# Turning 19 sets of context rows and weights in the three drain turns: 9, 9, 1 against 7, 6, 6

## The edit

The sets that each place of the three drain turns takes now come from a table. The sets per place were 3, 3, 3 / 3, 3, 3 / 1, 0, 0. They are 3, 3, 1 / 2, 2, 2 / 3, 3, 0.

```diff
         BANKS = 3
         PLAIN_JOBS = 3
+        JOBS_UP_TO = [0, 3, 6, 7, 9, 11, 13, 16, 19, 19]
...
-            at = BANKS * (3 * (i.off - ITEMS) + part)
-            each = BANKS
-            return range(min(at, len(turn_jobs)), min(at + each, len(turn_jobs)))
+            k = 3 * (i.off - ITEMS) + part
+            return range(min(JOBS_UP_TO[k], len(turn_jobs)), min(JOBS_UP_TO[k + 1], len(turn_jobs)))
```

## What the kernel has to compute

```python
for i in range(DEPTH):                       # 6: the attention
    xn = _layernorm(x, ln1_w[i], ln1_b[i])
    q, k, v = heads(xn @ wq[i]), heads(xn @ wk[i]), heads(xn @ wv[i])
    context = einsum('bhnd,bhne->bhde', softmax(k, axis=-2), v)
    x = merged(einsum('bhnd,bhde->bhne', softmax(q, axis=-1), context)) @ wo[i] + bo[i] + x
    hdn = leaky(_layernorm(x, ln2_w[i], ln2_b[i]) @ w1[i])
    x = hdn @ w2[i] + x
...
qp = q @ Wq.T                                # the cross attention
scores = einsum('bld,bmd->blm', qp, kv)
mem = take_along_axis(kv, argmax(scores)[..., None], axis=1)
mk, mv = split(mem @ Wkv.T)
out = softmax(qh @ mk.T * scale) @ mv @ Wc.T
...
h = silu(flat @ wg.T) * (flat @ wu.T)        # the experts, each with its own wg, wu, wd
acc = acc + w[:, None] * (h @ wd.T)
```

## The kernel as it stood

| | |
|---|---|
| time, median of 3 runs | 1124.37 us (1121.79 to 1124.91) |
| the profiled execution's own time | 1124.7 us |
| its span | 1123.0 us |
| TensorE busy | 1063.9 us (95%) |
| VectorE busy | 865.3 us (77%) |
| GpSimd busy | 749.6 us (67%) |
| ScalarE busy | 684.2 us (61%) |
| chain that ended last | PE 85%, DVE 8%, ACT 2%, POOL 2%, issue 2% |
| granted TensorE clock, mean of the run | 0.991 |

### One profiled run, no edit

The page is one execution under the profiler, slowest core; times in us unless marked ns, Lnnn a source line. Parts: engine busy times, 40 slices in busy tenths (PEclk is TensorE's granted clock), DMA queues, the critical chain, the costliest instruction groups (busy, mean ns, idle before and its releaser), DMA issues.

```text
span 1123.0 us, 22562 instructions
## 1 busy us (share of the span) xinstructions
PE 1063.9 (95%) x7032; PEld 923.4 (82%) x7032; DVE 865.3 (77%) x2622; ACT 684.2 (61%) x1285; POOL 749.6 (67%) x811
## 2 busy tenths in 40 slices
PE   4899999999999999999999978888899999999997
PEld 4799999998999999999999866666678787877885
DVE  3788878887777887888777868988777777677776
ACT  3566666666666666666665645555666566656654
POOL 5778877887777887788777623453366566556664
PEclk8999999999999999999999989999999999999999
DMA  8400010010001000000000011212133333333432
GB/s 243 119 1 1 1 30 1 1 30 3 1 1 29 1 1 1 29 1 2 1 1 2 24 34 31 55 30 55 59 98 118 129 116 123 115 119 108 130 112 74
DMA packets 44587, 57.06 MB, mean 51 GB/s; under 512 B 6904, under 2 KB 21184, under 8 KB 44480
## 3 DMA queue, kind: packets, MB, share of 16 engines
q1 hardware_dynamic: 44480, 55.74, 16.8%
HBM read 46.80 MB, written 2.62 MB: 44 GB/s over the span
## 4 chain that ended last, share of the span: by engine, by line
PE 85%; DVE 8%; ACT 2%; POOL 2%; issue 2%; DMA 1%; SPq 0%; DVEq 0%; POOLq 0%; ACTq 0%
PE bank L1823 16%; PE bank L1647 15%; PE bank L1649 14%; PE bank L1648 14%; PE bank L1642 5%; PE bank L1810 4%; PE bank L1796 4%; PE bank L1844 2%; PE bank L1788 2%; DVE hmax L1425 1%; PE bank L1869 1%; POOL gated L896 1%; PE bank L1882 1%; PE bank L1718 1%; PE bank L1865 1%
## 5 line engine op out<-in xcount | busy, mean ns | idle before, releaser
L896 POOL TENSOR_TENSOR gated<-silu,spread 128x512 f32<-128x512 f32 x128 | 165.0, 1291 | 122.7 <-ACT silu L1155 91.7
L746 POOL TENSOR_TENSOR y_lo<-y,y_hi 128x512 fp32r<-128x512 f32 x96 | 122.5, 1276 | 128.5 <-ACT y_hi L954 128.5
L1823 PE MATMUL bank<-w,hid 128*128 128x128 f32 x1536 | 189.3, 277 | 1.2 <-DVE hid L1218 0.6
L1823 PEld LDWEIGHTS bank<-w,hid 128*128 128x128 f32 x1536 | 181.3, 194 | 2.4 <-DVE hid L1218 1.2
L961 ACT ACTIVATE leaky<-bank 128x512 f32<-128x512 f32 x192 | 114.8, 598 | 96.7 <-PE bank L1649 89.4
L1553 DVE TENSOR_TENSOR eh_lo<-bank,eh_hi 128x512 fp32r<-128x512 f32 x136 | 93.5, 687 | 64.8 <-ACT eh_hi L1145 64.2
L1218 DVE TENSOR_TENSOR hid<-bank,leaky 128x512 f32<-128x512 f32 x192 | 129.9, 679 | 3.1 <-ACT leaky L961 2.6
L1145 ACT ACTIVATE eh_hi<-bank 128x512 fp32r<-128x512 f32 x136 | 81.3, 598 | 73.5 <-DVE bank L1598 71.5
L952 ACT ACTIVATE y<-bank,ln_cols 128x512 f32<-128x512 f32 x96 | 75.2, 783 | 78.1 <-PE bank L1642 76.7
L1647 PE MATMUL bank<-y_hi,w_hi 128*128 128x512 f32 x240 | 103.7, 432 | 8.2 <-POOL y_lo L746 4.3
L1155 ACT ACTIVATE silu<-bank 128x512 f32<-128x512 f32 x136 | 81.1, 596 | 39.1 <-PE bank L1649 37.3
(11 more groups left out here) (261 smaller groups left out, 3018.3 us busy)
## 6 DMA issues: line engine op xcount, KB each, us to landing
spread<-comb_rows SPq DMA_DIRECT2D x256, 128.0 KB, 2.9
q_stack<-qp_hi SPq DMA_DIRECT2D x64, 64.0 KB, 2.0
q_stack<-qp_lo SPq DMA_DIRECT2D x32, 64.0 KB, 2.0
out_x<-final SPq DMA_DIRECT2D x7, 256.0 KB, 3.2
w_in<-in_L_attn_w SPq DMA_DIRECT2D x6, 256.0 KB, 2.6
w<-in_L_attn_w SPq DMA_DIRECT2D x6, 256.0 KB, 3.4
X<-in_x SPq DMA_DIRECT2D x3, 256.0 KB, 3.8
ctx_rows<-in_ctx SPq DMA_DIRECT2D x1, 512.0 KB, 11.1
```

Source lines behind the costliest of these rows:

```text
L746: pool.tensor_tensor(lo[:], y[:], hi[:].bitcast(F32), ALU.subtract).then_inc(s_lo, 1)
L896: pool.tensor_tensor(gated[:, at, :], silu[:, at, :], spread[:, p % SPREADS, :], ALU.mult).then_inc(mx["gated"], 1)
L1823: ins = pe.matmul(res_ps[:, t, :], hid[:, c, t * P:(t + 1) * P], w_2[par(n3)][:, c, :], start=(c == 0), stop=(c == FC - 1))
```

## Forecast, written ahead of the run

TensorE was taken as the chain of waits almost throughout the last three attention turns, with VectorE's subtractions paid in turn three. Sums were -0.3 us with clock kept, +2 to +3.5 us with a fall; forecast 1126.0 us, range 1122.6 to 1128.8.

## On the chip

Change in run time: +0.35%.

The kernel became slower: 1128.22 us median of 11 executions (1125.22 to 1129.62) against 1124.31 us of before (11 executions), a ratio of 1.0035 with a 95% interval of 1.0020 to 1.0051. The same kernel was timed again in the experiments, with 1.0012 (1.0001 to 1.0022). So the sign is firm and the size is not: 1 to 4 us, and the spread has to be explained too. The profiled execution of after took 1128.22 us, its span is 1126.5 us.

A forecast was written before the change was run, and what follows sets the result against it.

The forecast's parts named there:

- Within 0.3%: Whole kernel: time within 0.3% of before, chance 0.67; faster by over 0.3% had 0.10.
- the case that had 0.23: Whole kernel: the changed kernel is slower, by more than 0.3%; chance 0.23.
- the forecast's two sums: Whole kernel: -0.3 us if the 12 transposes keep the clock up, +2 to +3.5 us if it falls.
- turn two starts 0.5 us earlier, and the first scores do not move: Turn one to two: five fewer transposes, about 0.11 us each; first scores still wait for GpSimd's context copy.
- the projection of turn two moves by about 0.2 us: Turn two: little of the 0.5 us survives; the down projection at 636.75 us moves by about 0.2 us.
- the first hidden block of turn three comes 0.55 us forward: End of turn two: VectorE subtracts two sets, one short, not three in 1.47 us; keys and block come 0.55 us forward.
- the 12 transposes of sets 14 to 16 fit into the hole ahead of it: Turn three: the transposes fit into TensorE's 2.2 us wait for the first hidden block.
- three subtractions between hidden blocks two and three: Turn three, VectorE: about 2.0 us of subtractions there; hidden blocks end near 651.5 us instead of 651.15.
- three more and the product: Turn three: three more subtractions, about 1.0 us, then log-max ending near 653.4; last down projection 2.2 us later.
- the new hole, some 3 us: TensorE before the log-max: the hole should make the clock fall too, perhaps slightly later; +2 to +3.5 us.

## Afterwards

### Why the prediction was right on the side and in its range, and wrong on turn two

The main cause of the slower time is the log-max product in turn three, the last of the three drain turns. It stands ahead of the attention's last down projection in TensorE's program and may run only when the last of the 19 sets has been subtracted on VectorE. With 9, 9 and 1 sets the last one was a single small set, subtracted at 648.54 us while TensorE worked on the last hidden blocks, and the product ran at 649.58, ahead of the projection at 651.20. With 7, 6 and 6 the last three subtractions come behind the last hidden block on VectorE. TensorE stood still for 1.84 us, the last 0.95 of them with the hidden blocks complete, and then the product itself ran on the path.

The numbers that show it: with 12 unused transposes put into TensorE's idle time of turn two, the changed kernel took 1127.97 us, 1.0039 (1.0025 to 1.0052) of before. With the same transposes and the product moved behind the projection it took 1124.42 us, 1.0000 (0.9987 to 1.0014). With nothing changed but the product's place it took 1123.56 us, 0.9997 (0.9980 to 1.0014), where the changed kernel had 1.0035 (1.0020 to 1.0051) and, timed again, 1.0012 (1.0001 to 1.0022). The same move was not tried in the kernel before; that it would gain nothing there is argued from its trace, where the product ends ahead of the last hidden block.

Point by point, with times counted from the last residual addition that both kernels reach by the same program. The changed kernel has two traces, and three of its variants have the same sets in every turn: product moved, TensorE's idle time of turn two filled, and both together.

- The forecast was 1126.0 us, with 1122.6 to 1128.8 as its range; 1128.2 and, timed again, 1126.0 us were measured. "Within 0.3%" was called the likeliest case, with 0.67. The first timing came out at 0.35%, in the case that had 0.23, and the second at 0.12%. The 1126.0 is not added up from steps: it lies between the forecast's two sums, -0.3 us if the clock holds and +2 to +3.5 us if it falls.
- Forecast: turn two starts 0.5 us earlier, and the first scores do not move. Right: turn two started 0.54 us earlier and the scores 0.02 us later.
- Forecast: the projection of turn two moves by about 0.2 us. This step failed. It came 0.16 us earlier in the three variants, where the clock did not fall in turn two, but 1.4 and 1.2 us later in the two traces of the changed kernel. I had read TensorE's wait ahead of the scores as harmless, since its end does not move. It grew from 0.35 to 1.67 us, and behind it the granted clock fell from 1.00 to 0.50, which is 2.4 to 1.2 GHz; the matmuls of the next hidden blocks took 0.63 us, not 0.40. In these two traces a wait that costs nothing by itself was paid for in the work behind it. That it raises the kernel's time is not shown: with the idle time filled the time was no lower.
- Forecast: the first hidden block of turn three comes 0.55 us forward. 0.47 us where the clock did not fall; 1.1 and 0.9 us later in the two traces of the changed kernel.
- Forecast: the 12 transposes of sets 14 to 16 fit into the hole ahead of it. They are sets 13 to 15; each has four blocks, so 12 is right, and they fit: 0.73 us of the wait were left.
- Forecast: three subtractions between hidden blocks two and three, and the last block near 651.5 us where it was at 651.15. From the first hidden block to the end of the last one it took 4.27 us, before 3.82. That is 0.45 us more; the forecast has 0.9.
- Forecast: three more and the product: the projection starts 2.2 us later. It started 3.5 and 2.9 us later in the two traces of the changed kernel, and 1.5 us later with the idle time of turn two filled. So the step was too large by 0.7 us, and what turn two lost was missing. From the first hidden block to the projection the changed kernel took 6.23 and 5.88 us, and 5.80 us with the idle time filled, against 3.87 before: 1.9 us of that are not the clock's. With the product moved it took 4.33 us, so 1.5 us belong to the wait and the product and 0.5 us to the later hidden blocks. Less the 0.5 us that turns one and two would give at full clock, 1.5 us are lost. At an equal mean clock of 0.991 the times say 1.8 us (1126.76 against 1124.95 us, 22 and 51 executions).
- Forecast: the new hole, some 3 us, should make the clock fall too, perhaps later: +2 to +3.5 us. The hole was 1.84 us. The clock fell, and later: the projection took 4.91 and 5.27 us, where before had 6.28 and a full clock gives 3.84. So the last projection won 1.4 and 1.0 us back, while turn two lost 1.6 and 1.4 us and the product 0.4 and 0.1 us. Over the three turns the clock cost 0.6 and 0.4 us more than before. The forecast came near to that only by chance, as it had no fall in turn two.

Between the two timings of the same changed kernel lie 2.2 us. The mean granted clock of its executions was 0.990 in the first and 0.992 in the second, and within the kernels 0.001 of clock goes with 0.77 us; that is 1.4 of the 2.2 us. Which falls of the clock in the whole execution make up this difference is open, since only profiled executions show where they lie.

Two findings keep the explanation from being simpler. With turn three loaded as in the change, but 9 and 4 sets ahead of it, the kernel took 1124.09 us, 0.9992 (0.9974 to 1.0009): its first hidden block of turn three came 0.8 us earlier than the change allows at its best, since one short set and not two full ones preceded the argmax on VectorE. And with three sets behind the last hidden blocks and almost nothing else moved, it took 1125.12 us, 0.9995 (0.9985 to 1.0006), with the wait plain in its trace (1.58 us) and 1.4 us more from hidden block to projection. At an equal clock these two are 0.6 and 0.55 us slower than before. So the wait is a cost that the sum of the turns can hide; in the change there was little to hide it, as its lighter turns one and two returned only 0.5 us.

In these traces TensorE took its instructions in the program's order, the product ahead of the ready projection. The Trainium skill, in "TensorE: Matmul & The Clock Gate", section "Architectural detail: the array is 16× 32×32, not 1× 128×128", says that ScalarE and VectorE are strictly first in, first out, and that TensorE can pull weight loads ahead of matmuls in flight. The trace agrees for the matmuls: none of the projection's 32 ran in the 0.95 us between its last hidden block and the product.

### What to carry to other kernels

Evening out work over the turns of a pipeline is not evening out the path: look for the one instruction that waits for the last piece, and for what stands behind it in its engine's program. If that piece must come late, move the waiting instruction behind the work that is ready; here that one move took back the loss, to 0.9997 (0.9980 to 1.0014) of before. Where TensorE gets less to do in front of a fixed event, count the hole as a risk for the clock of the work behind it, even when its end does not move.

### What the runs showed of the hardware that was not expected

- The granted clock fell to 0.50 behind a hole of TensorE as short as 1.67 us. TensorE was busy for 0.33 of the 2.00 us ahead of it, and matmuls of 0.40 us became 0.63 us.
- The same instructions, with the log-max product moved far behind them and a hole of 1.65 us, kept the clock at 1.00 in another execution. So a hole of this size is a chance of a fall, not a fall. The Trainium skill, in "TensorE: Matmul & The Clock Gate", section "HAM oscillation — how this bites in real kernels", describes a kernel whose clock falls again at each wait of TensorE; the traces here agree in kind, with two falls in three such holes.
- Where no fall came in one place, one often came in another. With 12 unused transposes in that hole the clock stayed at 1.00 in turn two and fell in the last projection, 5.36 us against 3.84, and the kernel was no faster; with the product moved as well it fell in between, at 645 to 648 us. With three sets behind the last hidden blocks of the kernel before, it stayed up through the three turns and fell at 664 to 666 us, where before had 1.00.
- Executions of one program differ by up to 8.7 us (1118.76 to 1127.45 us of before, at mean clocks of 0.998 and 0.989), and 0.001 of mean clock goes with 0.77 us. For differences of 1 to 2 us between kernels, means at an equal clock and stretches of the trace are worth reading beside the medians of a few executions.
